# Two weightings and one block's scale and split moved in the order of the second mixture of a fused two-layer kernel

**Profile.** One profiled execution on the slowest core, in us unless ns is written; L12 is line 12 of the kernel. 1 busy time (PEld: TensorE's weight loads), 2 busy tenths in 40 slices (PEclk: granted clock), 3 DMA queues, 4 the chain that ended last, 5 costly groups with the idle time before them and its releaser, 6 DMA issues.

```text
span 1128.9 us, 33888 instructions
## 1 busy us (share of the span) xinstructions
PE 1073.1 (95%) x13294; PEld 876.2 (78%) x13294; DVE 782.6 (69%) x2178; ACT 775.0 (69%) x1389; POOL 650.3 (58%) x635
## 2 busy tenths in 40 slices
PE   4689999999999999999999999999899999899997
PEld 3478988989899898989989989795677788455553
DVE  6557777777777777777777777636566665688777
ACT  5457767777777776767777776545355555889996
POOL 3578888888888888888888887634611110000000
PEclk9989999999999999999999999989999999999999
DMA  8664454444545346345445534149269993122121
GB/s 228 213 188 120 137 149 117 131 146 127 124 139 148 112 132 166 100 133 162 111 123 154 134 109 134 39 148 187 59 151 216 218 206 63 51 59 57 41 67 24
DMA packets 167725, 144.62 MB, mean 128 GB/s; under 512 B 37472, under 2 KB 143376, under 8 KB 167568
## 3 DMA queue, kind: packets, MB, share of 16 engines
q1 hardware_dynamic: 166560, 137.09, 46.9%
q10 hardware_dynamic: 1008, 5.38, 1.4%
HBM read 76.28 MB, written 8.09 MB: 75 GB/s over the span
## 4 chain that ended last, share of the span: by engine, by line
PE 90%; SPq 3%; DVE 2%; ACT 2%; issue 1%; DMA 1%; POOL 1%; ACTq 0%; DVEq 0%
PE ps_t L1788 26%; PE ps_o L1803 15%; PE ps_s L1778 14%; PE ps_s L1079 4%; PE ps_o L1046 4%; PE ps_m L1746 4%; PE ps_t L753 3%; PE ps_s L992 3%; PE ps_t L1020 2%; PE ps_m L1094 2%; PE ps_t L1094 2%; PE ps_o L1094 2%; PE ps_m L1821 2%; SPq L385 2%; PE ps_t L1079 1%; PE ps_o L1812 1%
## 5 line engine op out<-in xcount | busy, mean ns | idle before, releaser
L1645 DVE CUSTOM_DVE_ANT_0 sc<-ps_s,bias_sb 128x500 f32<-128x500 f32 x672 | 441.9, 674 | 192.8 <-PE ps_s L1778 188.7
L1521 ACT ACTIVATE ptT<-ps_t 125x512 f32<-125x512 f32 x672 | 381.1, 611 | 199.1 <-PE ps_t L1788 191.0
L1788 PEld LDWEIGHTS ps_t<-id_sb,sc 128*125 128x125 f32 x2688 | 403.5, 190 | 23.4 <-issue 0.6
L1387 POOL TENSOR_SCALAR sc<-sc,negmax 128x1500 f32<-128x1500 f32 x224 | 339.4, 1515 | 119.8 <-DVE negmax L1653 116.6
L1788 PE MATMUL ps_t<-id_sb,sc 128*125 128x128 f32 x2688 | 407.1, 274 | 0.0
L1778 PE MATMUL ps_s<-kst,qbd 120*128 120x500 f16 x672 | 258.0, 385 | 14.3 <-POOL qbd L1370 8.9
L1803 PE MATMUL ps_o<-ptT,vp 125*17 125x112 f32 x6144 | 172.6, 261 | 0.4 <-issue 0.4
L1803 PEld LDWEIGHTS ps_o<-ptT,vp 125*17 125x17 f32 x6144 | 140.5, 98 | 15.9 <-issue 0.8
L1370 POOL TENSOR_TENSOR qbd<-qs,window_sb 120x280 f16<-120x280 f16 x160 | 100.5, 652 | 6.9 <-DMA qs<-q_hl 6.9
L1189 DVE TENSOR_TENSOR kst<-kst 128x448 f16<-128x448 f32 x128 | 78.0, 622 | 33.9 <-ACT kst L1166 33.5
L1778 PEld LDWEIGHTS ps_s<-kst,qbd 120*128 120x128 f16 x672 | 67.4, 100 | 41.8 <-POOL qbd L1370 16.1
(11 more groups left out here) (232 smaller groups left out, 1426.6 us busy)
## 6 DMA issues: line engine op xcount, KB each, us to landing
kst<-kT SPq DMA_DIRECT2D x240, 118.1 KB
kst<-hl SPq DMA_DIRECT2D x240, 118.1 KB
kv<-in_ctx_dram SPq DMA_DIRECT2D x24, 672.0 KB
kvx<-in_ctx_dram SPq DMA_DIRECT2D x12, 672.0 KB
kst<-in_ctx_dram SPq DMA_DIRECT2D x12, 672.0 KB
sc<-w_rows SPq DMA_DIRECT2D x32, 224.0 KB, 3.4
k_kept<-kT SPq DMA_DIRECT2D x8, 756.0 KB, 5.5
ptT<-k_kept SPq DMA_DIRECT2D x8, 756.0 KB, 8.2
```

The lines of the kernel that those rows point to most:

```text
L1387: pool.tensor_scalar(sc[:, s, :], sc[:, s, :], negmax[:, s:s + 1], 1.0, ALU.add, ALU.mult).then_inc(shifted, 1)
L1521: act.activation(turned(t, q), ps_t[0:KP, q, :].rearrange("p (c r) -> p c r", r=P), ACT.Exp).then_inc(probs, 1)
L1645: dve.tensor_tensor_reduce(out=sc[:, s, KT * j:KT * (j + 1)], in0=ps_s[:, j, 0:KT], in1=bias_sb[:, t, KT * j:KT * (j + 1)], scale=SCALE0, ...
L1788: last = pe.transpose(ps_t[0:KP, q, P * c:P * (c + 1)], sc[:, slot(n), KP * cc:KP * (cc + 1)], id_sb[:, :])
```

**Timings so far.**

| what | value |
|---|---|
| median of three runs | 1131.0 us |
| profiled execution, its own time | 1130.75 us |
| profiled execution, span of the trace | 1128.9 us |
| mean granted TensorE clock | 0.989 of full speed |
| TensorE matmul busy over the span | 1073.1 us (95%) |
| VectorE busy over the span | 782.6 us (69%) |
| ScalarE busy over the span | 775.0 us (69%) |
| TensorE, VectorE and ScalarE busy in 990.00 to 1036.90 us | 46.90, 38.68 and 44.36 us |
| TensorE's share of the chain that ended last | 90% |

**Computes.**

```python
def _L1_ffn_ref(x, W_router, b_router, W1, b1, W2, b2):      # x: 1792 tokens x 128, after a layer norm
    ...
    logits = flat_x @ W_router + b_router
    top_vals, top_idx = jax.lax.top_k(logits, TOP_K)         # 2 of 8
    ...
    router_weights = jax.nn.softmax(sparse_logits, axis=-1)
    final_output = jnp.zeros_like(flat_x)
    for e in range(NUM_EXPERTS):
        expert_mask = jnp.any(top_idx == e, axis=-1)
        h = jax.nn.relu(flat_x @ W1[e] + b1[e])              # 128 -> 512
        y = h @ W2[e] + b2[e]                                # 512 -> 128
        w = router_weights[:, e] * expert_mask.astype(x.dtype)
        final_output = final_output + y * w[:, None]
```

**Patch.** In the vector engine's list, `weigh(0)` goes from behind the last split of unit 3 to behind that unit's second split, and `weigh(1)` from behind unit 4's splits to behind unit 3's; `weigh(2)` and all later ones keep their place. For the third block (units 16 to 23) the `scale` goes from unit 14, second slice, to unit 13, third slice; its `high` on ScalarE from the fourth to the first slice of unit 14; its `low_x` from behind unit 15's splits to behind unit 14's. The second and fourth blocks keep theirs. Nothing is added or taken away.

```diff
@@ mixture1_scalar @@
-                    if k in (5, 14, 18) and f == 3:
+                    if (k, f) in ((5, 3), (14, 0), (18, 3)):
                         high((5, 14, 18).index(k) + 1)
@@ mixture1_vector, behind(k) @@
-                if k in (3, 4):
-                    weigh(k - 3)
-                if k > 3:
+                if k > 2:
                     weigh(k - 2)
@@ mixture1_vector, the loop over k and f, behind low(dve, k, f) @@
                     if k == 2 and f == 1:
                         weights_vector(dve, 1, 0)
+                    if k == 3 and f == 1:
+                        weigh(0)
                     if k in (3, 4) and f == 2:
                         weights_vector(dve, 1, k - 2)
                     if k == 4 and f == 3:
                         invert_std(dve, 3, NQ - 1)
-                    if k in (5, 14, 18) and f == 1:
-                        scale(dve, 3, (5, 14, 18).index(k) + 1)
+                    if (k, f) in ((5, 1), (13, 2), (18, 1)):
+                        scale(dve, 3, (5, 13, 18).index(k) + 1)
...
-                if k in (6, 15, 19):
-                    low_x(dve, (6, 15, 19).index(k) + 1)
+                if k in (6, 14, 19):
+                    low_x(dve, (6, 14, 19).index(k) + 1)
                 behind(k)
```

**Estimate beforehand.** TensorE was taken to bound the kernel where the change acts; savings of 0.9 + 1.44 + 2.00 = 4.3 us from 1131.0 gave 1126.7 us, with a range of 1124.0 to 1129.6 us.

**Effect.** Change in run time: -0.51%.

| what | before | after |
|---|---|---|
| median | 1130.9 us (20 runs) | 1124.68 us (20 runs, 1122.63 to 1129.39) |
| ratio after to before | | 0.9949, interval [0.9939, 0.9959] |
| profiled execution, span of the trace | 1128.9 us | 1122.8 us |
| mean granted TensorE clock | 0.989 | 0.990 |
| first `up` of the second mixture starts | 960.00 us | 957.90 us |

The ratio is worth 5.8 us (4.6 to 6.9). The last two rows are read from the timelines: the start of the first matmul of line 1079, and the end of VectorE's one instruction of line 1223 (before 1123.75 + 0.69, after 1117.31 + 0.69).

A forecast was written before the change was run, and what follows sets the result against it.

The forecast's parts named there:

- The third gap: TensorE's 2.00 us idle before the third block's split input: low_x(2) a unit earlier is ready some 4.5 us early, saving 2.00 us.
- The second gap: TensorE's 1.44 us idle at down(4, 0): weigh(1) in front of unit 4's splits frees its bank, saving 1.44 us.
- The first gap: TensorE's 1.37 us idle ended by weigh(0): moved earlier, it waits 0.7 to 2.4 us for weights; 0.9 us counted saved.
- the sum of the gaps: Across the three TensorE gaps in the mixture: 0.9 + 1.44 + 2.00 = 4.3 us, taken off 1131.0 us.
- The prediction's way to a slower kernel: Load lands after 5.8 us, weigh(0) opens the first gap by 1.2 us, backlog gives both other gaps back: 1132.2 us.

**Why the prediction was right, and what it left out.**

**The cause.** The kernel got faster (1130.9 to 1124.68 us, ratio 0.9949 [0.9939, 0.9959]) because TensorE, busy without a break between the second and the third of its gaps in the second mixture (46.90 of 46.90 us), had three gaps there, each ended by an instruction that stood late in VectorE's list, and the moves shortened the first and closed the other two. This is shown for 4.3 us of the 5.8; the rest is taken up below. In the traces the mixture takes 160.10 us instead of 164.44 from its first `up` to the last block's sum. With the two weightings moved alone it took 162.28, with the third block's input alone 162.29: 2.16 and 2.15 us, which add up to the whole.

**The third gap.** The prediction said that the 2.00 us gap ended by the split of the third block's input would go. It did: that split now ends at 1034.65 us, and TensorE asks for it at 1037.00. The prediction had it ready 4.5 us before TensorE asks, and that was a misreading: 4.5 us (one unit) is how much earlier the split comes against its old place, and 2.16 of it close the gap, so that 2.35 are left, which was enough.

**The second gap.** It said that `weigh(1)` in front of unit 4's splits would free the bank for `down(4, 0)` and save 1.44 us. It did, and with `weigh(0)` put back behind unit 3 the gap stayed closed, so this is the doing of `weigh(1)` alone.

**The first gap.** It said that `weigh(0)` would now wait on VectorE for its weights, by 0.7 to 2.4 us, and it counted 0.9 of the gap's 1.37 us. The wait was 1.78 us, and the gap shrank by 0.57 us to 0.80. This term was sized too high by 0.3 us. The 0.9 us stand for a load that is there 3.7 us after its issue (982.38 - 0.90 - 0.68 = 980.80 us, and the issue was at 977.11), a value between the shortest landing of all 32 loads, 2.9 us, and the latest that would leave the gap as it was; measured were 4.0 us from issue to use (975.02 to 979.03). The trace of the kernel before had this figure already. Its first six loads, issued one behind the other in 2.71 us, landed after

```profile
DMA to landing us min/median/max: 4.0/5.0/5.3
```

and the shortest is the first of them. With 4.0 us the weighting would end at 981.8 instead of 982.38 us, and 0.6 us would have been counted. That this load is the whole of what is left of the gap was shown by filling the first slot of weights from other data, issued without the way through DRAM: the 0.80 us gap vanished, and the mixture took 159.13 us, 0.97 less. The Trainium skill, "PSUM — Partial Sum Buffer", section "Engine vs sequencer instructions", calls the queues of ScalarE, VectorE and GpSimd strictly first in, first out; the trace agrees: the next split starts at 979.63 us, behind the weighting that waited until 979.03.

**What an idle row does not count.** The three idle times that the prediction added up are a little less than what TensorE lost. Matmuls of 448 columns follow one another by 0.19 us, and one is shown as 0.35 us long. Counted from the start that was due to the start that came, the gaps were 1.53, 1.60 and 2.16 us, and what is left of the first is 0.96; that gives 0.57 + 1.60 + 2.16 = 4.33 us, the 4.34 of the traces, where 0.57 + 1.44 + 2.00 would give 4.01. The predicted 4.3 us was near because the first term was too high by 0.33 us and the other two too low by 0.32 together; that is luck.

**The size of the whole.** The predicted 1126.7 us is 2.0 us above the measured median, inside the range but near its lower end. The step that missed is the last one, that the sum of the gaps is all of the difference: the measured 5.8 us (4.6 to 6.9) are more than 4.3, if by little beyond the interval's edge, and a second comparison of the same kernels gave 4.9 us (3.1 to 6.6), which does include 4.3. The cause of this remainder stays open. One thing that could make the gaps cost more than their length was seen: in a second trace of the kernel before, the granted clock fell from 1.00 to 0.50 right behind the 2.00 us gap, and the mixture took 166.13 us, 1.69 more than in the first trace. Of three traces with that gap one shows it; none of the five traces without the gap shows a fall before the mixture's last matmul. The Trainium skill, "TensorE: Matmul & The Clock Gate", section "What's actually happening", says that the gate sets the clock by how busy the array has been; this one trace agrees, and the two others show the same idle time without a fall. One in three of 1.69 us would be 0.6 us on average, an estimate from three traces. How often it happens was not measured, and so it is not shown that it explains the remainder. The timed executions say only that the clock matters: of 21 of the kernel before on one chip, the four with a mean clock of 0.992 took 1128.45 to 1129.65 us, the fourteen with 0.989 took 1129.45 to 1133.95, and in which stretch they lost it is not recorded.

**The prediction's way to a slower kernel.** It was that the load lands 5.8 us after the issue and that VectorE and ScalarE then give the other gaps back. The load came 4.0 us after the issue, and no gap behind it opened. The prediction gave the splits behind it about a unit (4.5 us) of slack. In the kernel before, the next one ended at 980.64 us, 4.46 before TensorE took it up at 985.10; after the change it ended at 980.24, 2.20 before 982.44, which was enough.

**What lies ahead of the mixture.** The two first traces differ by 2.1 us there, and this is no effect of the change. From the last matmul of line 1788 (at about 750 us) to the first `up` of the mixture the kernel after took 208.7 us in two traces, and the kernel before 208.7 us in one and 210.4 in the other, where the granted clock from 755 to 765 us was 0.63 and 0.69 instead of 1.00. Three of the four kernels with a part of the change or an addition to it took 208.7 us as well, and one 207.2. What else differs was there much earlier: the hundredth matmul of line 1788 started at 77.12 and 79.11 us in the kernel before, at 76.76 and 77.25 in the kernel after, and between 77.87 and 81.77 in the other four, and from it to the last one all eight took 672.4 to 672.6 us. None of the moved instructions runs in those first 77 us, and what spreads them stays open; that the timed executions of the two kernels differ there by a microsecond or so is not excluded by two traces of each.

**What to carry to other kernels.**

Where one engine is full in the neighbouring stretches, count its few gaps one by one, name the instruction of another engine that ends each, and ask whether that instruction stood at the end of a queue only by its place in the list. Here such gaps added up (2.16 + 2.15 against 4.34 us). Before moving an instruction forward, take the arrival of each of its inputs from the trace, at the place and in the crowd where it is issued, not from the best case of the whole kernel. And where two traces differ, measure the same stretch in both from its own first instruction: here the spans differ by 6.1 us, and 2.1 us lay ahead of everything that was changed.

**What the runs showed of the hardware.**

- A gap of TensorE can cost more than its length: behind the same 2.00 us gap the granted clock stayed at 1.00 in two traces and fell to 0.50 in a third, where 5 us later it was back at 1.00 and 1.69 us had been lost.
- Of six loads of 224 KB issued within 2.71 us the first landed after 3.9 us and the last after 5.1 (4.0 and 5.3 in the kernel before), while the median of all 32 such loads of the kernel is 3.3 us.
- The same instructions ahead of the mixture took between 957.9 and 963.0 us in eight traces. The start made most of it: the latest had 23 matmuls done by 20 us where the earliest had 52, and was 5.0 us behind at the hundredth matmul of line 1788. The next 672.5 us were alike in all eight to 0.2 us, and on the 210 us behind them stretches at the lower clock made 1.7 us between two traces of one kernel.
